# ViT block on one core: bias, token roots and swapped rotary product on GpSimd, narrower first image, three bank pairs, new orders

## The chip, the cores and the metric

The kernel runs on one core of a Trainium2 chip. The core has five engines that each follow a program of their own: TensorE (PE in the profile; its weight loads are PEld), VectorE (DVE), ScalarE (ACT), GpSimd (POOL) and SyncE (SP, which here issues DMAs). They wait for each other through semaphores. The metric is the device time of one execution in microseconds (us); less is better.

## The reference

Sixteen images of 96x96 are cut into 36 patches of 16x16x3 and embedded (768 to 256), a class token and positions are added: 16 x 37 = 592 rows of 256 numbers, all in float32. Then one attention layer (16 heads of 16, with a layer norm per head and rotary positions on q and k) and one gated feed-forward layer (hidden 768), each with a residual:

```python
h = _L0_tok_ref(x, W, b, cls_token, pos_embed)                # 16 x 37 x 256
h = h + attn(_layernorm(h))
h = h + ffn(_layernorm(h))

def attn(x):
    q, k, v = (x @ w_qkv.T) split in 3, 16 heads of 16
    q, k = layer_norm(q, q_gamma, q_beta), layer_norm(k, k_gamma, k_beta)      # over the 16 numbers of a head
    q, k = q * cos + rotate_half(q) * sin, k * cos + rotate_half(k) * sin
    return softmax(q @ k.T * D ** -0.5) @ v @ w_proj.T + b_proj                # per image, 37 keys

def ffn(x):
    return (silu(x @ wg.T) * (x @ wu.T)) @ wd.T                                # weights are integers / 127
```

## The kernel before

**Tiles.** The 592 rows are five tiles of tokens t = 0..4 (four of 128 rows and one of 80) up to q, k and v and again from the projection on; attention runs over eight pairs p = 0..7 of two images. The feed-forward layer runs over twelve units u = 0..11 (six blocks of 128 hidden numbers for each half of 296 rows), then over the five tiles again.

**Steps.** Each engine has a written order of steps; a word such as `qk2` is step `qk` for tile 2. Per tile: `patchA..E` embed (the five letters are the tiles, the digit is the chunk of the 768 inputs), `embed` takes mean and variance on VectorE, `centre` subtracts the mean on ScalarE, `norm` transposes on TensorE and copies on ScalarE, `qk` and `v` project. For q and k, ScalarE squares (`squares`, L463), VectorE makes the two rotary products `part_a` = x cos (L615) and `part_b` = swapped halves of x times sin (L618), sums the squares, `add` adds the parts (VectorE or GpSimd, L269), `rms` scales by the heads' roots (L628 to L643), `rope` transposes on TensorE and adds the rotated beta (L655). GpSimd cuts the keys of a pair into masked copies (`cut`, L277). Per pair: `score`, `top` (row maxima on VectorE), `shift`, `exp`, `probT` (transposes, copied by ScalarE, L506), `mix` (probabilities times values, L911), division, `attnT`, and per tile `proj`, the residual with new moments (`proj` on VectorE, L667), the root of the second norm, `rescale`, `renorm`. Then `ffn` (gate and up products), `gate` (Silu on ScalarE, L522), `up` (product on VectorE, L712), `hid` (split in two parts), `down` and `step`.

**The roots of the layer norms.** For each of the ten (tile, norm) pairs ScalarE guesses the root by Ln and Exp (L420, L423), GpSimd adds EPS to the variance (`lift`, L372), and VectorE takes one Newton step (L574, L580) and for the second norm the shift (L586). The step's sign makes `rstd` negative.

**The bias** of the projection enters on TensorE, as two more products with one row of ones at the front of `proj` (`bp_hi`, `bp_lo`).

**Widths.** A pair's two images take the PE's columns 0 to 63 and 64 to 127. The first is computed 64 columns wide, of which 37 are of use, the second 38: `WIDE = [64, TOK + 1]`. `score` and `mix` use these widths for every pair.

**Banks.** Gates go to PSUM banks 2 and 3 in turn, ups to 0 and 1. So `ffn2` waits until Silu of unit 0 has read bank 2:

```python
if u >= 2:
    pe.wait_ge(silu_made, u - 1)
split_product(ps[:, GATE_BANK[u % 2], 0:COLS],
```

**Queues.** SP issues the input loads and then stores and reads back the values (`store`, `spread`). GpSimd issues the three loads of the feed-forward weights between its own steps.

## Time and profile before

| | |
|---|---|
| median of three runs | 95.25 us (94.79 to 95.54) |
| the profiled execution | 94.33 us |
| its span, first to last instruction | 92.5 us |
| busy in the span: PE, PEld, DVE, ACT, POOL | 84.7, 67.0, 66.5, 53.3, 31.5 us |
| granted TensorE clock in the whole span | 1.00 (its upper level, 2.4 GHz) |

A busy share says how full an engine is; where the kernel is late is read from the chain of work that ended last, which is followed back from the last instruction, and from what ended each idle stretch of TensorE. Durations below are means of a group or single instructions of the timeline. Ends of matmuls are modelled, so for TensorE the distance between the starts of two steps says more than a duration.

### The profile page before, as it was taken

What the parts mean: (1) busy time and instruction counts of PE and PEld (TensorE: products, weight loads), DVE (VectorE), ACT (ScalarE), POOL (GpSimd) and SP (SyncE); (2) the same over time, 40 slices, a digit from 0 to 9 for tenths busy, and PEclk for the clock granted to TensorE, in tenths of its full rate; (3) what the DMA queues carried; (4) which work ended last, traced back from release to release, by engine and by line L of the source; (5) the groups of instructions that cost most, each with busy time, mean ns of one, the idle gap of its engine ahead of it and who ended that gap; (6) DMA issues with size and microseconds to landing.
All of it is one profiled execution on the core that took longest, in us unless ns stands there. A gap on an engine that the chain in (4) does not pass through costs nothing.

```text
span 92.5 us, 2155 instructions
## 1 busy us (share of the span) xinstructions
PE 84.7 (92%) x774; PEld 67.0 (72%) x774; DVE 66.5 (72%) x161; ACT 53.3 (58%) x136; POOL 31.5 (34%) x55
## 2 busy tenths in 40 slices
PE   3998979999999999999999999999993999999960
PEld 1368859385857564786788878787683999999950
DVE  2138979778969999999875987756774887548550
ACT  5467816575766648665632937677549965434400
POOL 6995019893199792059045200000000000000000
PEclk9999999999999999999999999999999999999999
DMA  1899980006956815152012100000000000011004
GB/s 34 277 374 392 391 289 0 7 0 175 393 184 141 306 34 141 27 141 49 9 52 60 33 7 0 0 0 7 0 0 0 0 0 0 7 57 60 0 0 149
DMA packets 6084, 8.78 MB, mean 95 GB/s; under 512 B 3003, under 2 KB 4499, under 8 KB 6074
## 3 DMA queue, kind: packets, MB, share of 16 engines
q1 hardware_dynamic: 5642, 6.29, 21.1%
q0 software_dynamic: 432, 2.36, 7.8%
q8 instruction: 6, 0.10, 0.5%
q14 instruction: 4, 0.03, 0.1%
HBM read 7.25 MB, written 1.39 MB: 93 GB/s over the span
## 4 chain that ended last, share of the span: by engine, by line
PE 69%; DMA 8%; DVE 7%; ACT 7%; SPq 3%; issue 2%; DVEq 0%; ACTq 0%
PE ps L736 45%; DMA xw_in<-in_xwT 8%; PE ps L911 7%; PE ps L863 6%; PE ps L889 3%; PE ps L829 3%; ACT xw_in L506 2%; SPq L290 2%; PE ps L794 2%; PE ps L876 2%; ACT L522 1%; DVE wqk_in L555 1%; PE ps L923 1%; DVE wqk_mean L553 1%; DVE xw_lo L544 1%
## 5 line engine op out<-in xcount | busy, mean ns | idle before, releaser
L277 POOL TENSOR_TENSOR k_heads<-qkT,mask 128x592 f32<-128x592 f32 x7 | 8.2, 1176 | 10.1 <-DVE qkT L655 10.1
L736 PE MATMUL ps<-wqk_in,lnT 128*128 128x512 f32 (+1 forms) x20 | 9.6, 600 | 0.1
L736 PE MATMUL ps<-xw_lo,xw_hi 128*128 128x256 f32 (+1 forms) x30 | 8.6, 295 | 0.9 <-DVE xw_lo L544 0.8
L736 PE MATMUL ps<-lnT_hi,wg 128*128 128x296 f32 x24 | 7.3, 317 | 1.5 <-ACT xw_in L522 1.5
L506 ACT COPY xw_in<-ps 120x306 f32<-120x306 f32 x16 | 5.8, 416 | 4.7 <-PE ps L889 4.6
L736 PE MATMUL ps<-xw_hi 128*128 128x256 f32 (+1 forms) x30 | 8.2, 306 | 0.0
L372 POOL TENSOR_SCALAR lift<-mv 128x1 f32<-128x1 f32 (+1 forms) x10 | 2.6, 260 | 16.6 <-DVE mv L564 16.5
L736 PE MATMUL ps<-xw_hi,xw_lo 128*128 128x256 f32 (+1 forms) x30 | 8.1, 280 | 0.0
L494 ACT ACTIVATE xw_in<-ps 102x592 f32<-102x592 f32 x8 | 5.5, 684 | 4.5 <-PE ps L876 4.5
L544 DVE TENSOR_TENSOR xw_lo<-xw_in,xw_hi 128x848 fp32r<-128x848 f32 x6 | 6.3, 1042 | 2.4 <-ACT xw_hi L414 2.3
L911 PEld LDWEIGHTS ps<-v_rep,xw_in 120*64 120x64 f32 (+1 forms) x192 | 6.2, 125 | 1.8 <-ACT xw_in L506 1.1
L694 DVE TENSOR_TENSOR xw_lo<-xw_in,xw_hi 128x296 fp32r<-128x296 f32 x12 | 5.5, 459 | 2.5 <-ACT xw_hi L513 2.5
L911 PE MATMUL ps<-v_rep,xw_in 120*64 120x54 f32 (+1 forms) x192 | 7.0, 216 | 0.4 <-ACT xw_in L506 0.2
L712 DVE SCALAR_TENSOR_TENSOR xw_in<-ps,xw_in 128x296 f32<-128x296 f32 x12 | 5.6, 464 | 2.5 <-ACT xw_in L522 1.7
L736 PE MATMUL ps<-wd,xw_hi 128*128 128x256 f32 (+1 forms) x30 | 7.3, 280 | 0.0
L736 PE MATMUL ps<-wd,xw_lo 128*128 128x256 f32 (+1 forms) x30 | 7.3, 281 | 0.0
L522 ACT ACTIVATE xw_in<-ps 128x296 f32<-128x296 f32 x12 | 4.9, 417 | 4.1 <-PE ps L736 4.0
L677 DVE TENSOR_REDUCE top<-ps 102x16 fp32r<-102x592 f32 x8 | 6.2, 772 | 1.1 <-PE ps L863 1.0
L736 PE MATMUL ps<-lnT_lo,wg 128*128 128x296 f32 x24 | 6.9, 299 | 0.0
L736 PE MATMUL ps<-lnT_hi,wu 128*128 128x296 f32 x24 | 6.9, 299 | 0.0
L736 PE MATMUL ps<-lnT_lo,wu 128*128 128x296 f32 x24 | 6.8, 298 | 0.0
L736 PEld LDWEIGHTS ps<-xw_lo,xw_hi 128*128 128x128 f32 (+1 forms) x30 | 5.4, 180 | 1.8 <-DVE xw_lo L544 1.8
(105 smaller groups left out, 229.4 us busy)
## 6 DMA issues: line engine op xcount, KB each, us to landing
xw_in<-in_xwT SPq DMA_DIRECT2D x6, 424.0 KB, 5.6
v_rep<-v_dram SPq DMA_DIRECT2D x24, 33.8 KB
wg<-in_wgT POOLq DMA_DIRECT2D x1, 768.0 KB, 5.1
wu<-in_wuT POOLq DMA_DIRECT2D x1, 768.0 KB, 6.2
wd<-in_wdT POOLq DMA_DIRECT2D x1, 768.0 KB, 5.1
v_dram<-v_tok SPq DMA_DIRECT2D x4, 162.0 KB, 3.5
wqk_in<-in_wqkT SPq DMA_DIRECT2D x1, 512.0 KB, 7.9
out<-h SPq DMA_DIRECT2D x4, 128.0 KB, 1.8
```

What stands on the lines that cost most here:

```text
L277: engine.tensor_tensor(out=k_heads[:, p % K_RING], in0=kT[:, :, None, 2 * p * TOK:2 * (p + 1) * TOK].broadcast_to([P, KD, HALF_HEADS, 2 * ...
L494: nc.scalar.activation(prob[0:ROWS, p % 2, :].rearrange("p (c h k) -> p c h k", c=KD, k=VROW)[:, :, :, 0:TOK], s[:, :, :, 0:TOK], ACT.Exp) ...
L506: nc.scalar.copy(probT[0:REP * VROW, p % 2, 3 * i:3 * i + 3, :], ps[0:REP * VROW, PT_BANK + i, 0:3 * ROWS].rearrange("p (g n) -> p g n", g ...
L522: nc.scalar.activation(silu[:, u % 2, :], ps[:, GATE_BANK[u % 2], 0:COLS], ACT.Silu, scale=CODE_SCALE).then_inc(silu_made, 1)
L544: nc.vector.tensor_tensor(out=xw_lo[:, k, :], in0=xw_in[:, k, :], in1=xw_hi[:, k, :].bitcast(f32), op=ALU.subtract).then_inc(patch_lo, 1)
L677: nc.vector.tensor_reduce(tops, s, AX.X, ALU.max).then_inc(topped, 1)
L694: nc.vector.tensor_tensor(out=hid_lo[:, j, cols], in0=hid[:, u % 2, :], in1=hid_hi[:, j, cols].bitcast(f32), op=ALU.subtract).then_inc(hid ...
L712: nc.vector.scalar_tensor_tensor(out=hid[:, u % 2, :], in0=ps[:, UP_BANK[u % 2], 0:COLS], scalar=CODE_SCALE, in1=silu[:, u % 2, :], op0=AL ...
L736: m = nc.tensor.matmul(dst, lhs, rhs, start=first and i == 0, stop=last and i == len(steps) - 1)
L829: m = nc.tensor.transpose(ps[:, VT_BANK, w * n:(w + 1) * n], qk[0:n, t % 2, w * P:(w + 1) * P], ident[0:n, 0:n])
L863: m = nc.tensor.matmul(dst[:, :, 0:TOK], qT[rows, c, a:a + WIDE[j]], k_heads[rows, p % K_RING, c, :, j * TOK:(j + 1) * TOK], start=c == 0, ...
L911: m = nc.tensor.matmul(ps[q, MIX_BANK, cols], probT[0:REP * VROW, p % 2, g, q], v, start=True, stop=True)
```

## The change

1. `swap` on GpSimd makes `part_b` (the product with the swapped halves). GpSimd does not read PSUM, so ScalarE first copies q and k to SBUF (`qk_raw`), ahead of its squares. VectorE keeps only `part_a`.
2. The roots: `root` and `reroot` on GpSimd take lift, power -0.5 and, for the second norm, shift. The guesses of ScalarE and the Newton steps of VectorE are gone. The root is now positive, so signs move into copies that were there.
3. The bias: a table of 128 x 256 is loaded, and GpSimd adds it to `h0` (`bias`, 128x256 per tile). The two products with the row of ones leave `proj`.
4. The first image of a pair is 38 columns wide in `score` and `mix`, save in pair 0.
5. The first three units have bank pairs of their own: gates 2, 3, 4 and ups 0, 1, 5; from unit 3 on two pairs are used in turn.
6. New orders on PE, ACT, DVE and POOL.

```diff
-                steps = [(one_row[:, 0:n], bp_hi[:]), (one_row[:, 0:n], bp_lo[:])] + [(attnT[:, c, a:a + n], wp_in[:, c, :]) for c in range(KD)]
+                steps = [(attnT[:, c, a:a + n], wp_in[:, c, :]) for c in range(KD)]
...
+            def token_root(which, t):
...
+                nc.gpsimd.tensor_scalar(lift[0:n, i:i + 1], mv[0:n, which, t, 1:2], EPS, None, ALU.add).then_inc(lifted, 1)
+                pool.wait_ge(lifted, i + 1)
...
+                nc.gpsimd.tensor_tensor(out=rstd[0:n, i:i + 1], in0=lift[0:n, i:i + 1], in1=consts[0:n, 0:1], op=ALU.pow
+                                        ).then_inc(rstd_made, 1)
+                if which == 1:
+                    pool.wait_ge(rstd_made, i + 1)
+                    nc.gpsimd.tensor_scalar(shift[0:n, i:i + 1], mv[0:n, 1, t, 0:1], rstd[0:n, i:i + 1], -1.0, ALU.mult,
+                                            ALU.mult).then_inc(shift_made, 1)
...
+            def add_bias(t):
...
+                nc.gpsimd.tensor_tensor(out=h0[0:n, t, :], in0=h0[0:n, t, :], in1=bp_in[0:n, :], op=ALU.add
+                                        ).then_inc(biased, 1)
...
+            def swap_parts(t):
...
+                pool.wait_ge(qk_kept, t + 1)
+                if t >= 2:
+                    pool.wait_ge(parts_added[t - 2], 1)
...
+                nc.gpsimd.tensor_tensor(
+                    out=part_b[0:n, t % 2, :].rearrange(halves, w=2, h=HEADS, s=2),
+                    in0=qk_raw[0:n, t % 2, :].rearrange(halves, w=2, h=HEADS, s=2)[:, :, :, ::-1, :],
...
+                nc.scalar.copy(qk_raw[0:n, t % 2, :], ps[0:n, QK_BANK, :]).then_inc(qk_kept, 1)
                 nc.scalar.activation(square[0:n, t % 2, :], ps[0:n, QK_BANK, :], ACT.Square
...
-                        q = slice(64 * j, 64 * j + WIDE[j])
+                        q = slice(64 * j, 64 * j + (WIDE[j] if p == 0 else WIDE[1]))
...
+        def gate_bank(u):
+            return (2, 3, 4)[u] if u < 3 else (3, 2)[u % 2]
...
-                if u >= 2:
-                    pe.wait_ge(silu_made, u - 1)
...
+                if u == 2:
+                    pe.wait_ge(attn_made, PAIRS)
+                    pe.wait_ge(attnT_kept, PAIRS)
+                if u >= 3:
+                    pe.wait_ge(silu_made, bank_before(u) + 1)
...
-renorm0 rescale1 mix6 proj2 renewton2 rescale2 mix7 renorm1 proj3 renorm2 proj4 renewton3 rescale3 up0
+top7 renorm0 proj2 mix6 renorm1 mix7 renorm2 proj3 up0 proj4 hid0 up1 renorm3 up2 hid1 up3 hid2 renorm4
```

The new orders at three places, first TensorE from the projection of tile 3 to the first gate products. `wp_in,attnT` is a projection, `ident,xw_in` the transposes of the second norm, `ident,attn` those of attention, `wg` gate and `wu` up products. Before:

```order
L736 MATMUL ps<-bp_hi,one_row 128x256
L736 MATMUL ps<-bp_lo,one_row 128x256
L736 MATMUL ps<-wp_in,attnT 128x256 x2
L923 MATMUL ps<-ident,attn 128x102 x2
L794 MATMUL ps<-ident,xw_in 128x128 x2
L736 MATMUL ps<-bp_hi,one_row 80x256
L736 MATMUL ps<-bp_lo,one_row 80x256
L736 MATMUL ps<-wp_in,attnT 80x256 x2
L736 MATMUL ps<-lnT_hi,wg 128x296
L736 MATMUL ps<-lnT_lo,wg 128x296
```

Of the change (attention's result is now in the room named `xw_in`, so the row of L918 is its transposes):

```order
L789 MATMUL ps<-ident,xw_in 128x128 x2
L731 MATMUL ps<-wp_in,attnT 128x256 x2
L918 MATMUL ps<-ident,xw_in 128x102 x2
L731 MATMUL ps<-lnT_hi,wg 128x296
L731 MATMUL ps<-lnT_lo,wg 128x296
L731 MATMUL ps<-lnT_hi,wg 128x296
L731 MATMUL ps<-lnT_lo,wg 128x296
L731 MATMUL ps<-lnT_hi,wu 128x296
L731 MATMUL ps<-lnT_lo,wu 128x296
L731 MATMUL ps<-lnT_hi,wu 128x296
L731 MATMUL ps<-lnT_lo,wu 128x296
L731 MATMUL ps<-wp_in,attnT 80x256 x2
```

The last projection moved behind the first unit, and the four bias products of these two tiles are gone.

Second, ScalarE at the same place. `lnT_hi` is the copy of a transposed tile, `xw_in<-x,shift,rstd` a rescale, `xw_in<-ps 128x296` a gate. Before:

```order
L454 ACTIVATE lnT_hi<-ps 128x2x128
L420 ACTIVATE log_var<-mv,consts 128x1
L423 ACTIVATE guess<-log_var,consts 128x1
L420 ACTIVATE log_var<-mv,consts 80x1
L423 ACTIVATE guess<-log_var,consts 80x1
L522 ACT_TABLE_LOAD
L522 ACTIVATE xw_in<-ps 128x296 x2
L429 ACTIVATE xw_in<-x,shift,rstd 128x256
```

Of the change:

```order
L475 ACTIVATE lnT_hi<-ps 128x2x128
L523 COPY attnT<-ps 128x2x74
L546 ACT_TABLE_LOAD
L546 ACTIVATE xw_in<-ps 128x296
L537 CAST xw_hi<-xw_in 128x296
L449 ACTIVATE xw_in<-x,shift,rstd 128x256
L546 ACTIVATE xw_in<-ps 128x296 x2
```

The table load and the first gate stand no longer behind the guesses for tiles 3 and 4.

Third, GpSimd in the opening, from the heads' epsilon of tile 0 on. Before:

```order
L378 TENSOR_SCALAR head_eps<-mv 128x1
L372 TENSOR_SCALAR lift<-mv 128x1 x2
L378 TENSOR_SCALAR head_eps<-mv 128x1 x2
L365 COPY beta_all<-betaT 128x1184
L396 DMA wg<-in_wgT 128x1536
L372 TENSOR_SCALAR lift<-mv 128x1
L396 DMA wu<-in_wuT 128x1536
L269 TENSOR_TENSOR part_a<-part_a,part_b 128x512
L277 TENSOR_TENSOR k_heads<-qkT,mask 128x592
```

Of the change:

```order
L397 TENSOR_SCALAR head_eps<-mv 128x1
L382 TENSOR_SCALAR lift<-mv 128x1
L386 TENSOR_TENSOR rstd<-lift,consts 128x1
L397 TENSOR_SCALAR head_eps<-mv 128x1
L382 TENSOR_SCALAR lift<-mv 128x1
L386 TENSOR_TENSOR rstd<-lift,consts 128x1
L414 TENSOR_TENSOR part_b<-qk_raw,rope_b 128x512
L375 COPY beta_all<-betaT 128x1184
L414 TENSOR_TENSOR part_b<-qk_raw,rope_b 128x512
L288 TENSOR_TENSOR k_heads<-qkT,mask 128x592
L280 TENSOR_TENSOR part_a<-part_a,part_b 128x512
L426 DMA wg<-in_wgT 128x1536
```

Two roots and a swap stand ahead of the copy of beta, a second swap ahead of the first cut, and the weight loads come later.

## Rows read from the trace of the kernel before

**Rows 1.** The page, busy time, share of the span and instructions of each engine.

```profile
PE 84.7 (92%) x774; PEld 67.0 (72%) x774; DVE 66.5 (72%) x161; ACT 53.3 (58%) x136; POOL 31.5 (34%) x55
```

**Rows 2.** Stretches: length, busy PE, PEld, DVE, ACT, POOL (instructions), clock, DMA, GB/s.

```profile
16.60:38.80 22.20, 21.87 (x160) 14.10 (x160) 19.36 (x50) 15.23 (x45) 13.61 (x25) 1.00 0.47 145
38.80:67.00 28.20, 27.80 (x373) 21.98 (x371) 22.21 (x60) 16.40 (x46) 7.17 (x9) 1.00 0.13 31
67.00:71.00 4.00, 2.52 (x18) 2.29 (x17) 1.90 (x7) 2.60 (x6) 0.21 (x1) 1.00 0.00 0
```

**Rows 3.** The chain that ended last, at the first units: start, us, what.

```profile
67.22 0.43 DVE x L667
...
68.98 1.28 ACT L522
...
70.27 0.43 ACT xw_in L522
...
70.83 1.33 PE ps L736 x8
```

**Rows 4.** Timeline of PE, the wait ahead of unit 2.

```profile
70.83 0.37 PE L736 MATMUL ps<-lnT_hi,wg 128*128 128x296 f32 x1 [1.48 <-ACT xw_in L522]
```

**Rows 5.** Timeline of PE: projection of tile 1 and the step behind it.

```profile
54.23 0.38 PE L736 MATMUL ps<-bp_hi,one_row 1*128 1x256 f32 x1
...
54.65 1.13 PE L736 MATMUL ps<-wp_in,attnT 128*128 128x256 f32 x4
...
55.43 0.61 PE L876 MATMUL ps<-top,minus_ident 102*102 102x304 f32 x2
```

**Rows 6.** Groups with shapes apart: mix weight loads and score matmuls, both widths.

```profile
L911 PEld LDWEIGHTS ps<-v_rep,xw_in 120*64 120x64 f32 x96 | 6.2, 137 | 1.8 <-ACT xw_in L506 1.1 <-issue 0.4
L911 PEld LDWEIGHTS ps<-v_rep,xw_in 120*38 120x38 f32 x96 | 5.2, 113 | 0.0
...
L863 PE MATMUL ps<-k_heads,qkT 64*64 64x148 f32 x64 | 5.8, 298 | 0.2 <-ACT xw_in L494 0.2
L863 PE MATMUL ps<-k_heads,qkT 64*38 64x148 f32 x64 | 5.7, 294 | 0.0
```

**Rows 7.** The chain that ended last: the last patch split, first q/k, one mix.

```profile
11.84 1.05 DVE xw_lo L544
...
15.26 1.24 DVE wqk_in L555
...
16.63 3.72 PE ps L736 x13
...
56.22 0.80 PE ps L911 x19
```

**Rows 8.** Groups: parts and sums, cuts, lifts, guesses, squares (busy, mean ns, idle before).

```profile
L277 POOL TENSOR_TENSOR k_heads<-qkT,mask 128x592 f32<-128x592 f32 x7 | 8.2, 1176 | 10.1 <-DVE qkT L655 10.1
...
L269 POOL TENSOR_TENSOR part_a<-part_a,part_b 128x512 f32<-128x512 f32 (+1 forms) x3 | 3.8, 1270 | 3.6 <-DVE part_b L618 3.5
...
L618 DVE TENSOR_TENSOR part_b<-ps,rope_b 128x512 f32<-128x512 f32 (+1 forms) x5 | 3.4, 681 | 0.0
...
L463 ACT ACTIVATE square<-ps 128x512 f32<-128x512 f32 (+1 forms) x5 | 3.0, 595 | 1.6 <-PE ps L736 1.6
L420 ACT ACTIVATE log_var<-mv,consts 128x1 f32<-128x1 f32 (+1 forms) x10 | 3.0, 297 | 3.3 <-DVE mv L564 3.1
...
L372 POOL TENSOR_SCALAR lift<-mv 128x1 f32<-128x1 f32 (+1 forms) x10 | 2.6, 260 | 16.6 <-DVE mv L564 16.5
```

**Rows 9.** Timeline: two places where VectorE and GpSimd worked together.

```profile
28.23 0.69 DVE L643 TENSOR_TENSOR qk<-part_a,hrstd 128x512 f32<-128x512 f32 x1
28.30 0.67 POOL L378 TENSOR_SCALAR head_eps<-mv 128x1 f32<-128x1 f32 x1
...
42.60 1.26 POOL L269 TENSOR_TENSOR part_a<-part_a,part_b 80x512 f32<-80x512 f32 x1
...
43.53 0.38 DVE L628 TENSOR_TENSOR hnewton<-hguess 80x32 f32<-80x32 f32 x1
```

More of the change, by code:

```diff
@@ L169, in build @@
         stats, mv = sb("stats", [P, 2, NT, 6]), sb("mv", [P, 2, NT, 2])
-        log_var, guess, newton, rstd, shift, lift = (
-            sb(name, [P, 2 * NT]) for name in ("log_var", "guess", "newton", "rstd", "shift", "lift"))
+        rstd, shift, lift = (
+            sb(name, [P, 2 * NT]) for name in ("rstd", "shift", "lift"))
         head_eps = sb("head_eps", [P, NT])
-        consts = sb("consts", [P, 3])
+        consts = sb("consts", [P, 2])
         lnT = sb("lnT", [P, KD, T])
@@ L197, in build @@
         ln = x_room[:, room:room + NT * DIM].rearrange("p (t n) -> p t n", t=NT)
+        room += NT * DIM
+        attn = x_room[:, room:room + 2 * DIM].rearrange("p (u h d) -> p u h d", u=2, d=HD)
         silu = x_room[:, 0:T].rearrange("p (u n) -> p u n", u=2)
@@ L366, in spread_beta @@
                                       ).then_inc(beta_made, 1)
-            def lift_variance(which, t):
+            def token_root(which, t):
                 n, i = TILES[t][1], which * NT + t
@@ L398, in _ @@
             steps = {"add": lambda t: add_parts(pool, nc.gpsimd, t), "cut": lambda p: cut_heads(pool, nc.gpsimd, p),
-                     "beta": lambda _: spread_beta(), "bias": lambda _: split_bias(), "load": load_ffn,
-                     "lift": lambda t: lift_variance(0, t), "headeps": lift_heads, "relift": lambda t: lift_variance(1, t)}
+                     "beta": lambda _: spread_beta(), "swap": swap_parts, "bias": add_bias, "load": load_ffn,
+                     "root": lambda t: token_root(0, t), "headeps": lift_heads, "reroot": lambda t: token_root(1, t)}
             for stage, i in POOL_ORDER:
@@ L725, in _ @@
                      "top": take_top, "mix": normalise, "proj": residual,
-                     "renewton": lambda t: norm_scale(1, t), "rescale": norm_shift, "renorm": lnT_lower,
+                     "renorm": lnT_lower,
                      "up": hidden, "hid": hidden_lower, "down": result}
```

171 lines of the change are left out of this document (71 added, 100 removed).

## Prediction

> **What bounds the kernel now.** I read the busy shares first. TensorE is busy 84.7 of 92.5 us, VectorE 66.5, ScalarE 53.3, GpSimd 31.5 [rows 1]. So the first question for each edit is what it takes off TensorE or off a wait of TensorE. The table by stretch says where such waits are: in 16.6 to 38.8 us TensorE lacks 0.33 us, in 38.8 to 67 another 0.40, and in 67 to 71 it lacks 1.48 of 4.00 [rows 2]. The body is thus a full TensorE with nearly no holes, and there is one hole. The chain of waits tells whose hole it is: residual of tile 4 on VectorE, moments, guess on ScalarE, then the table load for Silu of 1.28, the first gate of 0.43, and only then unit 2 on TensorE at 70.83 [rows 3]. The timeline puts 1.48 us of idle there down to the gate (L522) [rows 4]. In the opening the chain goes over the splitting of the patches and the centring of wqk on VectorE, which starts at 15.26, lasts 1.24, and releases the first q/k product at 16.63 [rows 7]; the change touches none of those two.
>
> **The change, part by part.** *Bias off TensorE.* In projection 1 the bias products start at 54.23 and the first real product at 54.65, so 0.42 us pass; the whole projection takes 1.20 to the next step [rows 5]. Some of the 0.42 may be the switch from one kind of product to the other, which another step before it would then pay. Unit 2's eight products of 296 columns take 1.33 [rows 3], that is 0.166 each and 0.14 for 256 columns, so two are worth at least 0.29. Bounds 0.29 and 0.42; I take 0.33, nearer the lower since a switch is always left. Five projections: -1.65 (bounds -1.45 and -2.1). GpSimd does the sum in SBUF with 128x256, half of the 1.27 us of a 128x512 sum [rows 8]: 0.65, five times, and the residual of tile t waits for it. These stand among the cuts and between the second norm's roots, where GpSimd has room: it works 7.17 of 28.2 us there [rows 2]. Cost nothing; without that cover 0.65 each.
>
> *38 columns.* A mix takes 0.80 on the chain [rows 7]. It is 24 pairs of load and product in two column strips that run beside each other. Its loads cost 137 ns at 64 columns and 113 at 38 [rows 6]. If the wider strip sets the length and goes by its loads, a mix falls to 0.80 x 113/137 = 0.66. Seven mixes: -0.98; the other bound is 0, if something both widths share sets it. I take -0.9, since the products at 54 columns or less are short work against such loads. Scores get nothing: their products take 298 and 294 ns at the two widths [rows 6], as they go by the 148 moving columns.
>
> *Three bank pairs, no guesses ahead of the table load.* Unit 2 no longer needs the gate, the table load stands right behind the last `attnT` copy, and the last projection lies between units 0 and 1, so its residual, root and rescale have two more units to finish in. Take that together: the 1.48 us [rows 4] go. What is late next is unit 3, which needs Silu 0 and its product: load 1.28, gate 0.43 and a product on VectorE of about the same, some 2.2 us in all, against a projection and two units of at least 1.33 each [rows 3]. So nothing takes its place: -1.5 (bound 0 to -1.5).
>
> *Roots.* ScalarE loses 20 guesses of 0.30, some 5.9 us, and gains five copies of q and k; those are like the squares, 0.595 [rows 8], 3.0 us. VectorE loses five `part_b` of 0.68 [rows 8] and 25 small steps. Neither sets the pace, so that is worth nothing by itself; it makes room. The power on GpSimd stands in no row. The nearest is the lift of 128x1, 0.26 [rows 8]; the far one is a full cut, 1.18 [rows 8]. I take 0.35, since for one column what counts is the start of the instruction, whichever function it is. At that price the new chain (lift 0.26, power 0.35, shift 0.26) is shorter than guess, guess, Newton, root and shift.
>
> *Swap on GpSimd.* 1.27 us as for the sum of the same shape, against 0.68 on VectorE [rows 8]; the copy of 0.595 stands ahead of it and of the squares. In the opening and the body I walked the new orders with these durations. From the end of a q/k product to finished sums it was square 0.60, part_a, part_b and squares' sum 0.68 each, before the add; now it is copy 0.60, square 0.60, part_a and sum 0.68 each on one side, copy and swap 1.87 on the other, so the sides are equal and the chain is hardly longer. But GpSimd is now in use for 5 x 1.27 + 5 x 0.65 + 10 x 0.35 = 13 us more, most of it between 17 and 50 us.
>
> *Working at the same time.* Two places show what it does [rows 9]. A head epsilon of 128x1 (a lift of that size takes 0.26 on average [rows 8]) started at 28.30 under a VectorE product with both inputs in SBUF (28.23 to 28.92) and took 0.67, ending at 28.97; and a step of 80x32 on VectorE (L628) began at 43.53 under a GpSimd sum that ended at 43.86 and took 0.38. Each time the later one ended just behind the earlier one. So a swap holds up VectorE steps that read two operands from SBUF (heads' roots, scaling, add), by up to 1.27 us, and is held up by them. Walking the orders I find four such meetings: add 0 with the copy of beta, the roots of tile 1 with add 1, those of tile 2 with swap 3, add 3 with cut 4. Each is worth 0 to 1.27; mean 0.6, 2.4 us in sum. TensorE doesn't lose all of it, because it has patches, values or the other pair's steps in between, and once late by 0.5 us it meets the next one with that slack. I take +0.9 on TensorE (bounds 0 and 3.0). The Trainium skill (SBUF — State Buffer, Who interferes with whom) says that a VectorE instruction with two SBUF inputs and a GpSimd one that reads SBUF exclude each other, the later one waiting in full. By that rule the trace agrees, with the 0.67 and the 0.38 us, and it speaks against this change. The skill's engine selection (GPSIMD Engine Reference, Engine selection) would keep a two-input elementwise step off GpSimd, about twice as slow; here it is 1.27 against 0.68, and the sum above already has it.
>
> *Orders in the opening.* Counted in the orders, 14 chunk steps of patches lay ahead of the first q/k product and now 12.7 (the fill of TensorE while the patches were still being split is less). 1.3 steps of three products by 0.14: +0.5, done later on a full TensorE (bounds 0.3 and 0.7).
>
> **Sum.** -1.65 - 0.9 - 1.5 + 0.9 + 0.5 = -2.65. The profiled execution took 94.33, so 91.7 for one like it; it was 0.9 below the median of the three runs, 95.25. The median becomes 92.6. The outer sums of the bounds are -5 and +2; not all ends meet.
>
> **The rivals.** *A, forecast:* TensorE loses its bias, strips and hole, and new waits take a third back: 91.7 to 93.5 us. *B, the waits stay hidden:* orders with slack absorb every meeting, +0.9 becomes 0 and a mix and a projection save their far bounds: 95.25 - 4.0 = 91.2. For it: VectorE and ScalarE have room [rows 1]. Against: already now 0.7 us are lost in the body with GpSimd much emptier [rows 2]. *C, GpSimd takes it back:* swap, add and cut follow each other on one engine, 1.27 + 1.27 + 1.18 per tile, in front of scaling and of the next score. If TensorE pays the full 3.0 for these instead of 0.9, 92.6 + 2.1 = 94.7, no change by measure. For it: the opening is where VectorE was 19.4 of 22.2 us busy and GpSimd 13.6 [rows 2], and swaps 0 to 3 all fall there. *D, slower:* the power on GpSimd is a long routine. Ten of them; two stand ahead of swap 0 and hold the first tile, one ahead of swap 2, two between cuts 3 and 5, and one before each rescale. At 1.18 us instead of 0.35 about three of the ten show on TensorE, +2.5, 95.1. Above some 1.5 us each it is slower than before by over 1%: with 2 us, 3 x 1.65 = +5, 97.6. For it: no row shows this function. Against: the ten lifts of the same shape take 0.26 on average [rows 8].
>
> **How the numbers follow.** A 0.58, B 0.17, C 0.16, D 0.09. Likeliest time 92.6. The range is that of A with B's side and most of C's: 90.9 to 94.8, leaving out D and the ends. A measurement of this kernel tells about 1% from no change, so faster means under 94.3. A and B are faster (0.75), C in four of ten cases (0.06): 0.81. Same: the rest of C and part of D, 0.11. Slower: 0.08.
>
> **What would show it.** Right: projections of about 0.87 from start to next step; mixes of about 0.66; no wait ahead of unit 2, and unit 3 following on; power below 0.5. The swap at about 1.27, and instructions of L639 that last longer than 0.69 under GpSimd. Wrong: mixes still at 0.80 (then +0.9); waits of TensorE for `rope`, `score` or the transposes of the second norm above 2 us in sum (C); power rows near or above 1 us (D); or a hole that only moved, at unit 3 or 5, behind the crowd of rescale, renorm and gate on ScalarE.

## The result and the profile after

| | before | after |
|---|---|---|
| median | 95.02 us (94.73 to 95.54) | 90.72 us (89.61 to 92.0, four runs) |
| the profiled execution, its span | 94.33, 92.5 us | 91.32, 89.5 us |
| mean granted TensorE clock there | 1.00 | 0.98 |

The ratio is 0.945, with an interval of 0.940 to 0.950; ratios, here and below, leave out executions that were over 1.5% longer than the fastest of their kernel. The forecast was 92.6 with a range of 90.9 to 94.8: the direction was right, the kernel gained 4.3 us instead of 2.65, and the time lies 0.2 us below the range. Of the four runs the two at full clock took 90.12 and 89.61 us, the two with a mean clock of 0.98 and 0.96 took 91.32 and 92.0. That spread is itself a result, told below.

First the page after, busy shares, then its TensorE row and its clock row in 40 slices of 2.2 us:

```profile
PE 81.6 (91%) x764; PEld 66.1 (74%) x764; DVE 60.0 (67%) x131; ACT 50.6 (57%) x121; POOL 47.9 (54%) x75
...
PE   3998658999999999999999999998999999999960
...
PEclk9999997599999999999999999999999999999999
```

TensorE lost 3.1 busy us against [rows 1], VectorE 6.5, and GpSimd went from 31.5 to 47.9. The clock row is new: 7 and 5 in slices 7 and 8.

The costliest groups after, the three new kinds of work among them (line, engine, operation, count, busy, mean ns):

```profile
L414 POOL TENSOR_TENSOR part_b<-qk_raw,rope_b 128x512 f32<-128x512 f32 x4 | 5.2, 1301 | 2.9 <-ACT qk_raw L486 2.9
...
L386 POOL TENSOR_TENSOR rstd<-lift,consts 128x1 f32<-128x1 f32 x8 | 5.0, 631 | 0.7
...
L405 POOL TENSOR_TENSOR h<-h,bp_in 128x256 f32<-128x256 f32 x4 | 2.9, 732 | 0.0
L639 DVE TENSOR_TENSOR qk<-part_a,hrstd 128x512 f32<-128x512 f32 x4 | 2.8, 692 | 0.1
```

The swap is 1.30 (forecast 1.27), the bias 0.73 (0.65), the power 0.63 on average (0.35), 0.54 to 0.58 each but for one of 1.08, which began beside VectorE's add 3. The scaling (L639) keeps its 0.69: in these orders no swap stands on it.

TensorE around the first units, timeline (start, us, engine, line, tiles), which answers to [rows 3, 4]:

```profile
63.62 1.03 PE L731 MATMUL ps<-wp_in,attnT 128*128 128x256 f32 x4
...
64.72 0.41 PE L731 MATMUL ps<-lnT_hi,wg 128*128 128x296 f32 x1
...
65.92 1.03 PE L731 MATMUL ps<-wp_in,attnT 128*80 128x256 f32 x4
...
67.87 0.30 PE L731 MATMUL ps<-lnT_hi,wg 128*128 128x296 f32 x1
```

No row has a wait. Unit 2 follows unit 1 at 67.87, where before 1.48 us were lost. The projection and the step behind it answer to [rows 5], here with projection 0:

```profile
48.01 1.05 PE L731 MATMUL ps<-wp_in,attnT 128*128 128x256 f32 x4
48.71 0.61 PE L871 MATMUL ps<-top,minus_ident 102*102 102x304 f32 x2
49.43 0.73 PE L906 MATMUL ps<-v_rep,xw_in 120*38 120x54 f32 x24
50.09 1.09 PE L731 MATMUL ps<-wv_in,lnT 128*80 128x256 f32 x4
```

This projection takes 0.70 from its start to the next step (48.01 to 48.71), where projections 0 and 1 took 1.21 each; the five take 0.76 on average (0.67 to 0.87) instead of 1.26, and the forecast had 0.87. The mix takes 0.66 (49.43 to 50.09) instead of 0.80 [rows 7].

And the opening on TensorE, where the clock fell:

```profile
13.95 0.38 PE L731 MATMUL ps<-xw_lo,xw_hi 128*128 128x256 f32 x1 [0.44 <-DVE xw_lo L567]
14.17 0.28 PE L731 MATMUL ps<-xw_hi,xw_lo 128*128 128x256 f32 x1
14.29 0.36 PE L731 MATMUL ps<-xw_hi 128*128 128x256 f32 x1
14.44 0.42 PE L731 MATMUL ps<-xw_lo,xw_hi 128*128 128x256 f32 x1
14.65 0.41 PE L731 MATMUL ps<-xw_hi,xw_lo 128*128 128x256 f32 x1
...
19.42 1.88 PE L731 MATMUL ps<-wqk_in,lnT 128*128 128x512 f32 x4
```

After several short waits for the split of the patches each product takes 0.21 us from start to start (14.44 to 14.65) instead of 0.12 (14.17 to 14.29): the lower level of the clock, 1.2 GHz, for 3.4 us. The first q/k product came at 19.42 us; before at 16.63 [rows 7].

### The profile page after: what moved, and what is told of

Same layout as the page of the kernel before. It is cut to its first block, busy times and chain, and to the rows that moved or that the text cites. A ratio compares the mean times of both kernels' runs of the same rounds, so it can differ in the third digit from the quotient of the medians.

```text
span 89.5 us, 2111 instructions
## 1 busy us (share of the span) xinstructions
PE 81.6 (91%) x764; PEld 66.1 (74%) x764; DVE 60.0 (67%) x131; ACT 50.6 (57%) x121; POOL 47.9 (54%) x75
## 4 chain that ended last, share of the span: by engine, by line
PE 72%; DVE 8%; DMA 8%; ACT 5%; SPq 2%; issue 2%; DVEq 0%; ACTq 0%
PE ps L731 47%; DMA xw_in<-in_xwT 8%; PE ps L858 6%; PE ps L906 6%; PE ps L884 5%; DVE xw_lo L567 4%; PE ps L824 3%; PE ps L789 2%; PE ps L871 2%; ACT xw_in L530 2%; DVE part_a L280 1%; SPq L301 1%; PE ps L918 1%; ACT xw_hi L444 1%; DVE h L696 1%
## 5 line engine op out<-in xcount | busy, mean ns | idle before, releaser
L731 PE MATMUL ps<-xw_lo,xw_hi 128*128 128x256 f32 (+1 forms) x30 | 9.4, 322 | 2.5 <-DVE xw_lo L567 2.5
L731 PE MATMUL ps<-xw_hi 128*128 128x256 f32 (+1 forms) x30 | 9.4, 345 | 0.2 <-ACT xw_hi L444 0.2
L731 PEld LDWEIGHTS ps<-xw_lo,xw_hi 128*128 128x128 f32 (+1 forms) x30 | 6.2, 207 | 3.8 <-DVE xw_lo L567 3.5
L731 PE MATMUL ps<-xw_hi,xw_lo 128*128 128x256 f32 (+1 forms) x30 | 8.8, 303 | 0.0
L414 POOL TENSOR_TENSOR part_b<-qk_raw,rope_b 128x512 f32<-128x512 f32 (+1 forms) x5 | 6.5, 1303 | 3.0 <-ACT qk_raw L486 2.9
L537 ACT CAST xw_hi<-xw_in 128x296 fp32r<-128x296 f32 x12 | 5.3, 438 | 4.5 <-DVE xw_in L707 4.5
L444 ACT CAST xw_hi<-xw_in 128x848 fp32r<-128x848 f32 x6 | 5.4, 900 | 3.2 <-DMA xw_in<-in_xwT 3.2
L906 PEld LDWEIGHTS ps<-v_rep,xw_in 120*38 120x38 f32 (+1 forms) x192 | 5.2, 115 | 2.0 <-ACT xw_in L530 1.2
```

The lines of the kernel that those rows point to most:

```text
L414: nc.gpsimd.tensor_tensor(out=part_b[0:n, t % 2, :].rearrange(halves, w=2, h=HEADS, s=2), in0=qk_raw[0:n, t % 2, :].rearrange(halves, w=2, ...
L444: nc.scalar.copy(xw_hi[:, k, :], xw_in[:, k, :]).then_inc(patch_hi, 1)
L537: nc.scalar.copy(hid_hi[:, j, half * COLS:(half + 1) * COLS], hid[:, u % 2, :]).then_inc(hid_hi_made, 1)
L731: m = nc.tensor.matmul(dst, lhs, rhs, start=first and i == 0, stop=last and i == len(steps) - 1)
L906: m = nc.tensor.matmul(ps[q, MIX_BANK, cols], probT[0:REP * VROW, p % 2, g, q], v, start=True, stop=True)
```

## The experiments

They are called e1 to e12 below, in their order. In each I give beside the median "the body": from the start of the transposes of tile 0 (`rope0`) to the start of the last step of the down product (`step5`) on TensorE, read from the trace. It leaves the opening out, and with it the clock. It is 63.92 us before and 59.21 after, in the profiled run of each. Intervals are of the ratio to the kernel before.

**The changed kernel again.**

> The changed kernel as it is, to have its time and its granted clock beside the next three. In its first profile TensorE waited for the patch splits, ran from 14.2 to 17.7 us at half clock, and reached the first q/k product at 19.2 us; before it was 16.6 with the clock at 1.00 throughout. Theory GATE (the thin opening order lets TensorE idle and its clock falls in some executions): some executions again have a clock of 0.96 to 0.98 and are 1 to 2 us longer, 91 to 92 us against 89.6 to 90.1. Rival CHANCE (the low clock was a matter of that chip): all at 1.00, 89.6 to 90.1.

90.79 us (89.91 to 91.73), ratio 0.949 (0.941 to 0.957). Three of four executions had a mean clock of 0.96 to 0.98, and the fourth, at 1.00, took 89.91. The clock row of its profile:

```profile
PEclk9999985899999999999999999999999999999997
```

The fall is there again, one slice earlier. It does not come in every execution: over all kernels of this study with the changed kernel's order in TensorE's opening, 8 of 30 executions have a mean clock below 0.99 (5 of them among the 8 of the changed kernel itself), with the opening filled as in the next experiment 1 of 20, and with the opening of the kernel before 1 of 58. Against 1 of 58 the 8 of 30 are clear of chance; against 1 of 20 they are not quite.

**Filling TensorE in the opening.**

```diff
-patchA2 patchA3 patchA4 patchA5 patchB2 patchB3 patchB4 patchC2 patchC3 patchC4 norm0 patchB5 patchE0 qk0
-norm1 patchC5 v0 patchD2 patchD3 patchD4 qk1 patchD5 patchE1 rope0 norm2 patchE2 patchE3 v1 qk2 score0
+patchA2 patchD2 patchA3 patchC2 patchA4 patchA5 patchB2 patchB3 patchB4 patchC3 patchC4 norm0 patchB5 patchE0 qk0
+norm1 patchC5 v0 patchD3 patchD4 qk1 patchD5 patchE1 rope0 norm2 patchE2 patchE3 v1 qk2 score0
```

> The changed kernel with two patch steps of tiles 3 and 2 (chunk 2) put back between the first steps of tile 0, where the kernel before had them, and nothing else. GATE: TensorE has work while the splits are made, the clock stays at 1.00 in every execution, the first q/k product comes some 0.6 us earlier: 89.1 to 89.8, and no long executions. Rival DATA (the late landing of the patches, not the order, sets the opening): the first q/k product and the spread of times as in the changed kernel.

91.26 us, ratio 0.956 (0.952 to 0.959), no faster than the changed kernel. One of four executions had a mean clock of 0.98 and took 93.96. In the profile the clock stayed up and the first q/k product came at 17.21, 2.2 us earlier, but `rope0` at 25.95 only 0.4 earlier. Three views of it: what TensorE waited for, VectorE, GpSimd.

```profile
PE ps L824 <- DVE qk L639: 2.1, 1, 2.1
```

```profile
21.91 1.56 DVE L280 TENSOR_TENSOR part_a<-part_a,part_b 128x512 f32<-128x512 f32 x1 [0.29 <-POOL part_b L414]
...
23.89 1.28 DVE L633 SCALAR_TENSOR_TENSOR hrstd<-hnewton,hguess 128x32 f32<-128x32 f32 x1
```

```profile
21.74 1.17 POOL L375 COPY beta_all<-betaT 128x1184 f32<-128x1184 f32 x1
23.82 1.30 POOL L414 TENSOR_TENSOR part_b<-qk_raw,rope_b 128x512 f32<-128x512 f32 x1 [0.91 <-ACT qk_raw L486]
```

The sum of the parts of tile 0 (both inputs in SBUF) began under GpSimd's copy of beta, and took 1.56 instead of 0.69: 0.56 behind the end of the copy. A root step of 0.19 began 0.07 behind the start of swap 1 and took 1.28, to just past its end. Those are the meetings of the prediction. By the Trainium skill (SBUF — State Buffer, Who interferes with whom) such pairs of instructions exclude each other in full; with these two pairs the trace agrees. So the meetings are real. In the changed kernel's own profile add 0 met the copy too (1.30 us), and TensorE, late by the lower clock, did not wait for it.

**The bias back on TensorE.**

```diff
+                steps = [(one_row[:, 0:n], bp_hi[:]), (one_row[:, 0:n], bp_lo[:])] + [(attnT[:, c, a:a + n], wp_in[:, c, :]) for c in range(KD)]
-                steps = [(attnT[:, c, a:a + n], wp_in[:, c, :]) for c in range(KD)]
```

> The changed kernel with the two bias products back ahead of each projection and no bias sums on GpSimd. The prediction gave the bias 0.33 us a projection, 1.65 in all. The first trace suggests more: projections went from 1.26 to 0.80 us, 2.3 in all. Theory FULL (a pair of bias products costs 0.42 to 0.46 and nothing hides it): 2.1 to 2.3 us slower than the changed kernel, about 92.0. Prediction's size: 1.65 slower, 91.5. Rival SLACK (projections wait for attention anyway): under 1.0 slower.

93.13 us (92.99 to 93.41), ratio 0.977 (0.974 to 0.980); body 62.55, 3.34 longer. The five projections take 0.51, 0.54, 0.51, 0.52 and 0.46 more, and four steps beside them 0.1 more each: 2.9 in all. The rest is a wait of 0.4 to 0.5 for a cut on GpSimd, where the splitting of the bias stood again. Projection 1:

```profile
56.45 0.38 PE L736 MATMUL ps<-bp_hi,one_row 1*128 1x256 f32 x1
...
56.88 1.13 PE L736 MATMUL ps<-wp_in,attnT 128*128 128x256 f32 x4
```

The pair costs 0.43 before the first real product (56.45 to 56.88), and the real products behind it take 0.11 more than without it, 0.54 in all. My 0.33 took a switch off; without the pair there is none left to pay.

**Two bank pairs in the changed kernel.**

```diff
-            return (2, 3, 4)[u] if u < 3 else (3, 2)[u % 2]
+            return (2, 3)[u % 2]
```

> The changed kernel with two bank pairs for gates and ups from the first unit on, orders and the rest as changed. The prediction gave 1.5 us to bank pairs and roots together. Theory ROOTS (the hole went because the table load and the first gate no longer stand behind the guesses of tiles 3 and 4, and because a projection lies between units 0 and 1): 0 to 0.3 us slower than the changed kernel, TensorE waits at unit 2 under 0.3. Rival BANKS (the third pair fills the hole): 1.0 to 1.5 slower, with a wait at unit 2 for the gate.

90.0 us, ratio 0.943 (0.940 to 0.946), body 59.21: nothing changes. (One execution, with a mean clock of 0.95, took 95.96.) What TensorE waited for in it, behind the 1.4 us of the start:

```profile
PE ps L824 <- DVE qk L639: 0.6, 1, 0.6
PE ps L731 <- DVE xw_lo L567: 0.4, 1, 0.4
PE ps L906 <- ACT xw_in L530: 0.2, 1, 0.2
```

No wait for a gate (L546), so the third bank pair bought nothing in these orders. With the bias back (above) or the swapped product back (below) there is no such wait either; that leaves the order and the missing guesses, which no run separates.

The 0.6 for the scaling (L639) is a new wait. Add 0 met GpSimd's copy of beta, the first of the four meetings in the prediction, and took 1.56 instead of 0.68. The swap of tile 1, for its part, began 0.12 behind the scaling of tile 0 (24.13 to 24.82) and took 1.74 instead of 1.30:

```profile
21.92 1.56 DVE L280 TENSOR_TENSOR part_a<-part_a,part_b 128x512 f32<-128x512 f32 x1
```

```profile
24.25 1.74 POOL L414 TENSOR_TENSOR part_b<-qk_raw,rope_b 128x512 f32<-128x512 f32 x1 [1.32 <-ACT qk_raw L486]
```

The mean clock of this profile is 1.00 and the first q/k product comes at 17.44, so I also use it below as the changed kernel at full clock. The mean hides one thing:

```profile
9.27 0.41 PE L731 MATMUL ps<-xw_lo,xw_hi 128*128 128x256 f32 x1
9.48 0.41 PE L731 MATMUL ps<-xw_hi,xw_lo 128*128 128x256 f32 x1
```

Until 10.3 us its products stand 0.21 apart, as at the lower level, and from 10.71 on 0.12. So do those of six more profiles (bias on TensorE, 64 columns, swap on VectorE, beta on VectorE, part a late with and without the filling), up to 10.1 to 10.7 us, while the other seven stand 0.12 apart from 6 to 7 us on. In the changed opening the clock fell again in both profiles in which it had risen early (the changed kernel and its repeat) and in none of the five in which it rose late. In those two TensorE had run ahead of the splits and waited four and three times (0.42 to 0.69 us each); in the five it was still busy with the first chunks and waited once or twice (0.17 to 0.44). That fits the waits as the cause of the fall, and would say why only some executions show it, but seven profiles are few, and nothing here sets the time of the first rise.

**64 columns again.**

```diff
-                        q = slice(64 * j, 64 * j + (WIDE[j] if p == 0 else WIDE[1]))
+                        q = slice(64 * j, 64 * j + WIDE[j])
```

> The changed kernel with the first image 64 columns wide in every pair again. Theory LOADS (a mix is set by the weight loads of its wider column strip): mixes of pairs 1 to 7 take 0.80 instead of 0.66 us, seven times, and scores stay at 0.65: 0.9 to 1.0 slower than the changed kernel, the stretch from the first transposes of q and k to the last product 60.2 us instead of 59.2. Rival HIDDEN (mixes wait for the probabilities' copies anyway): under 0.3 slower.

90.47 us, ratio 0.953 (0.950 to 0.956), body 59.85, 0.64 longer. Mixes 1 to 5 go back from 0.66 to 0.80, while 6 and 7 take 0.84 from start to next step at either width: what stands behind them is not ready sooner. Its weight loads take 138 and 114 ns at the two widths, as in [rows 6].

**The swapped product back on VectorE.** The changed orders stay; the copy on ScalarE and the five swaps on GpSimd go (its first order row is shown).

```diff
+                nc.vector.tensor_tensor(out=b.rearrange("p w h (s d) -> p w h s d", s=2),
-                nc.scalar.copy(qk_raw[0:n, t % 2, :], ps[0:n, QK_BANK, :]).then_inc(qk_kept, 1)
-headeps0 root0 headeps1 root1 swap0 beta0 swap1 cut0 add1 load0 headeps2 root2 swap2 cut1 cut2 add2
+headeps0 root0 headeps1 root1 beta0 cut0 add1 load0 headeps2 root2 cut1 cut2 add2
```

> The changed kernel with the product of swapped halves back on VectorE from PSUM, without the copies of q and k on ScalarE and without swap on GpSimd; orders else as changed. Theory COVER (the prediction: the move is worth nothing in the body, TensorE sets the pace there with either, and in the opening it costs): body within 0.3 us of 59.2, first transposes of q and k 0.5 to 1.2 us sooner after the first q/k product, so the same time or up to 1 us less than the changed kernel. Rival NEEDED (without the move VectorE becomes late and its meetings hold scores and transposes): 0.5 to 2 us slower, with waits of TensorE for VectorE in the body.

92.85 us, ratio 0.976 (0.972 to 0.981), body 62.09, 2.9 longer. TensorE waits 1.5 us for the scaling, in two places, 0.4 for a `part_b` and 0.2 for a division. The first of the two, on VectorE and on TensorE:

```profile
37.14 0.68 DVE L616 TENSOR_TENSOR part_b<-ps,rope_b 128x512 f32<-128x512 f32 x1
...
38.89 0.69 DVE L641 TENSOR_TENSOR qk<-part_a,hrstd 128x512 f32<-128x512 f32 x1
```

```profile
39.63 0.66 PE L826 MATMUL ps<-ident,qk 128*128 128x128 f32 x4 [0.79 <-DVE qk L641]
```

The `part_b` of the next tile stands ahead of the roots and the scaling of this one, and TensorE waits for the scaling: VectorE's 0.68 is on the path, through its order. I had said of the swap that VectorE does not set the pace, so that taking it off is worth nothing by itself. In the changed orders it is worth 2.9. This does not say that the move alone, in the old orders, brings 2.9: the kernel before has `part_b` on VectorE and only 0.4 us of waits of TensorE between `rope0` and the first units, so the new orders need the move rather than gain by it. The move alone was not tried.

**Three bank pairs alone, in the kernel before.**

```diff
-        GATE_BANK, UP_BANK = [2, 3], [0, 1]
+            return (2, 3, 4)[u] if u < 3 else (3, 2)[u % 2]
```

> The kernel before with three bank pairs for units 0 to 2 and nothing else: guesses still stand ahead of the table load. ROOTS (what made the hole is the late rescale, root and table load, not the bank): the wait only moves from unit 2 to the transposes of tile 3 or to unit 3, 0 to 0.7 us less than before. BANKS: the hole of 1.5 us is gone, 1.2 to 1.5 less.

94.62 us over ten runs, ratio 0.9963 (0.9934 to 0.9991). The hole moves by one unit and keeps most of its size:

```profile
72.23 0.44 PE L803 MATMUL ps<-ident,xw_in 128*128 128x128 f32 x2 [1.10 <-ACT xw_in L438]
```

Unit 2 runs on, then TensorE waits 1.10 for the rescale of tile 3 on ScalarE, which stands behind the same table load and gates. Of the three edits the prediction took together, the banks alone give 0.4, and in the changed kernel nothing.

**Beta on VectorE, swap 0 ahead of root 1, and the filled opening.** A repair of the meetings in the filled kernel.

```diff
-embed0 centre0 embed1 embed2 parts0 squares0 add0 rootms0 rms0 embed3 rope0 parts1 squares1 rootms1 rms1
+embed0 centre0 embed1 beta0 embed2 parts0 squares0 add0 rootms0 rms0 embed3 rope0 parts1 squares1 rootms1 rms1
-headeps0 root0 headeps1 root1 swap0 beta0 swap1 cut0 add1 load0 headeps2 root2 swap2 cut1 cut2 add2
+headeps0 root0 swap0 headeps1 root1 swap1 cut0 add1 load0 headeps2 root2 swap2 cut1 cut2 add2
```

> The changed kernel with two patch steps put back into the opening (as in the run of that name), the copy of beta moved from GpSimd to VectorE, into its idle time ahead of tile 2's moments, and swap 0 ahead of tile 1's root on GpSimd. In the run with the patch steps alone, add 0 took 1.56 us instead of 0.68 beside the copy of beta, the heads' root of tile 0 took 1.28 instead of 0.19 beside swap 1, and TensorE waited 2.13 us for the scaled q and k. Theory PORT (a two-operand step on VectorE and a step on GpSimd that reads SBUF exclude each other, the later one waits in full): both go, the wait falls below 0.6, 1.3 to 1.9 us less than with the patch steps alone, about 89.2. Rival CHAIN (the copy of q and k, swap, add and roots are themselves too long for the opening): the wait stays above 1.2 and the time within 0.5 of the run with the patch steps alone, 91.

89.89 us (89.6 to 90.4), ratio 0.948 (0.944 to 0.952). `rope0` came at 23.79, 2.2 earlier than with filling alone, and without a wait. The body grew to 60.42, 1.2 longer. GpSimd, VectorE and TensorE at that place:

```profile
42.65 0.64 POOL L421 DMA_DIRECT2D wd<-in_wdT  x1
43.31 1.32 POOL L409 TENSOR_TENSOR part_b<-qk_raw,rope_b 80x512 f32<-80x512 f32 x1
```

```profile
42.85 2.33 DVE L634 TENSOR_TENSOR qk<-part_a,hrstd 128x512 f32<-128x512 f32 x1
```

```profile
45.24 0.66 PE L824 MATMUL ps<-ident,qk 128*128 128x128 f32 x4 [0.76 <-DVE qk L634]
```

A scaling of 0.69 took 2.33, past the end of swap 4, though it had started 0.46 ahead of the swap. One gain upstream moved two engines against each other and made a new meeting 20 us later.

**Part a of tile 4 behind the scaling of tile 3.** One exchange on VectorE, on top of the last kernel.

```diff
-mix1 parts4 rms3 squares4 top4 rope3 mix2 proj0 rootms4 mix3 rms4 top5 rope4 mix4 top6 mix5 cut7 proj1
+mix1 rms3 parts4 squares4 top4 rope3 mix2 proj0 rootms4 mix3 rms4 top5 rope4 mix4 top6 mix5 cut7 proj1
```

> e8_beta_on_vector with one exchange on VectorE: part_a of tile 4 goes behind the scaling of tile 3 (L634) instead of ahead of it. In e8 that scaling started at 42.85, under GpSimd's issue of the wd load (42.65 to 43.29), was overtaken by swap 4 (43.31 to 44.63), took 2.33 us instead of 0.69 and left TensorE idle for 0.76 at rope 3. PORT, my theory of the loss: the scaling now starts at about 42.2, ahead of both, takes 0.69, rope 3 has no wait, the body from rope 0 to step 5 falls from 60.4 to 59.3, the median is 88.8 to 89.2, ratio near 0.937. Rival ORDER (the body of e8 is longer for another reason, the weight loads or cuts that come earlier against the pairs' steps): the body stays at 60.2 or more and the median at 89.7 to 90.1 even with a scaling of 0.69.

89.03 us (88.57 to 89.12), ratio 0.937 (0.934 to 0.939), and the body is 59.22, to 0.01 that of the changed kernel. VectorE and GpSimd at the same place:

```profile
42.67 0.69 DVE L634 TENSOR_TENSOR qk<-part_a,hrstd 128x512 f32<-128x512 f32 x1
43.28 0.68 DVE L611 TENSOR_TENSOR part_a<-ps,rope_a 80x512 f32<-80x512 f32 x1
```

```profile
43.73 1.32 POOL L409 TENSOR_TENSOR part_b<-qk_raw,rope_b 80x512 f32<-80x512 f32 x1
```

The scaling ends before the swap begins, and TensorE waits no more for it; `part_a`, with one input in PSUM, keeps its 0.68 under it. This is the fastest version, below both kernels, with every run inside 0.6 us.

**The load of wd moved away.** On top of that, `load2` ahead of swap 3 in GpSimd's order.

```diff
-headeps3 load1 headeps4 swap3 bias0 cut3 root3 cut4 root4 load2 swap4 add4 cut5 reroot0 bias1 cut6 bias2
+headeps3 load1 headeps4 load2 swap3 bias0 cut3 root3 cut4 root4 swap4 add4 cut5 reroot0 bias1 cut6 bias2
```

> e9_parts_late with GpSimd's issue of the wd load moved ahead of swap 3, away from the scaling of tile 3. It tells whether that issue (0.64 us on GpSimd) holds VectorE's two-input steps, as the start of the 2.33 us in e8 under it suggests. If it does, a two-input VectorE step beside the issue at its new place (about 36.4 to 37.1) takes 0.2 to 0.6 longer than its kind. If it does not, none is longer, and the time is that of e9_parts_late within 0.3 us, minus or plus what swaps 3 and 4 shift (swap 3 later by 0.64, swap 4 earlier by as much). Expected: 88.8 to 89.5, ratio 0.935 to 0.945.

89.25 us, ratio 0.941 (0.938 to 0.944), and its profile has a wait of 0.3 for a cut that came later. No two-input VectorE step met the issue at its new place, so whether an issue on GpSimd holds them is not answered here. Other traces have such cases. In e8 itself the scalings of tiles 1 and 2 began under the issues of wg (28.24, issue 27.59 to 28.38) and of wu (35.61, issue 35.03 to 35.67) and took 0.69 each. In the kernel before, a sum of the same size began 0.21 us into the issue of wu, as the lost scaling did into that of wd (0.20), and kept its 0.68:

```profile
20.96 0.58 POOL L396 DMA_DIRECT2D wu<-in_wuT  x1
```

```profile
21.17 0.68 DVE L269 TENSOR_TENSOR part_a<-part_a,part_b 128x512 f32<-128x512 f32 x1
```

So an issue alone does not hold a two-input step. In e8 alone a swap followed the issue well inside the scaling; at the two other places in e8 it was a short head epsilon, and that one waited. The Trainium skill (SBUF — State Buffer, SBUF: two separate sides) gives the port pair that the two engines share to whichever instruction starts first, for its whole length. The swap of tile 1 in e4 agrees (it began 0.12 behind the scaling and took 1.74 instead of 1.30); the scaling at 42.85 does not. Why it lost with a start 0.46 us ahead of the swap stays open.

**The same without the filling.** Beta on VectorE, swap 0 early and part a late, with TensorE's order of the changed kernel.

> e9_parts_late with the opening of the changed kernel on TensorE: two patch steps less ahead of the first q/k product (patchC2 and patchD2 back at the places of the changed kernel). It separates the filling from the other edits. GATE (filling keeps TensorE at its upper clock and costs nothing): the granted clock falls in part of the executions, the first q/k product comes at 17.2 with the full clock and at 18.5 to 19.3 without, and the median is 0.3 to 1.0 above e9_parts_late, with a wider spread. Rival THIN (two patch steps less on the way to the first q/k product are a gain where the clock stays up): 0.2 to 0.5 below it, 88.4 to 88.8.

90.42 us (89.23 to 90.95), ratio 0.945 (0.941 to 0.950), spread as widely as the changed kernel. The profiled run, at 90.71 one of three between 90.67 and 90.95 that the ratio leaves out, had the full clock and its first q/k product at 17.50, like e9's 17.57, but this row in the body:

```profile
48.87 0.73 PE L906 MATMUL ps<-v_rep,xw_in 120*38 120x54 f32 x24 [1.64 <-issue]
```

Without that wait its body is 60.84 - 1.64 = 59.20, that of e9. The profile names no releaser. This mix reads values that come back by DMA, and the DMA engines were busy until 48 us; but they were so in e9 too (0.86 of 47 to 48 us), where the same mix began at 47.26 without a wait. The cause stays open. Only one run of six had a clock under 0.99, so GATE is not borne out: the median lies 1.4 above e9, more than forecast, and the other three executions, 0.9 above it by their median (89.89), were not profiled. What the filling is worth is thus not separated from this wait.

**The bias alone, in the kernel before.**

```diff
-cut1 headeps4 add2 cut2 cut3 cut4 add4 cut5 cut6 relift0 relift1 relift2 relift3 relift4
+cut1 headeps4 add2 cut2 bias0 bias1 bias2 cut3 cut4 add4 bias3 cut5 bias4 cut6 relift0 relift1 relift2 relift3 relift4
-                steps = [(one_row[:, 0:n], bp_hi[:]), (one_row[:, 0:n], bp_lo[:])] + [(attnT[:, c, a:a + n], wp_in[:, c, :]) for c in range(KD)]
+                steps = [(attnT[:, c, a:a + n], wp_in[:, c, :]) for c in range(KD)]
```

> The kernel before with the bias alone changed: GpSimd adds a 128x256 table to h0 (bias 0 to 2 after add 2, ahead of the third cut, where GpSimd waited 5.1 us; 3 and 4 around the sixth cut), and the two products with one row are gone. Nothing else. e3 put the bias back into the changed kernel and cost 2.9 us of the body, with a wait for a cut mixed in. SWITCH (a product of one row costs 0.5 us per projection and 0.1 in the step next to it, 0.58 in all, whatever the orders are): each projection falls from 1.20 to 0.70, the body by 2.9 us, the median to 92.1 to 92.6, ratio near 0.97. FORECAST (0.33 per projection, the rest stays): the body falls by 1.65, median 93.3 to 93.6, ratio near 0.983. If the changed orders are what let the engines use the time, the projections fall and waits of TensorE elsewhere take it back: the sum of waits grows by 1 us or more and the median stays above 93.8.

93.63 us (93.3 to 94.04), ratio 0.984 (0.980 to 0.988), body 62.56, 1.36 shorter. Projections 0, 1 and 2 fall by 0.51, 0.51 and 0.46, as SWITCH says; 3 and 4 fall by 0.07 and 0.10, where TensorE then waits for something else (0.2 for a division behind projection 3; the hole ahead of unit 2 stays, with 1.3). And the three sums on GpSimd were not free:

```profile
35.85 2.09 POOL L383 TENSOR_TENSOR h<-h,bp_in 128x256 f32<-128x256 f32 x3
```

```profile
36.28 0.34 DVE L624 TENSOR_TENSOR hnewton<-hguess 128x32 f32<-128x32 f32 x1
36.66 0.65 DVE L626 SCALAR_TENSOR_TENSOR hnewton<-ssum,head_eps,hnewton 128x32 f32<-128x32 f32 x1
...
38.63 0.18 DVE L624 TENSOR_TENSOR hnewton<-hguess 128x32 f32<-128x32 f32 x1
38.85 0.25 DVE L626 SCALAR_TENSOR_TENSOR hnewton<-ssum,head_eps,hnewton 128x32 f32<-128x32 f32 x1
```

```profile
41.07 0.40 PE L917 MATMUL ps<-ident,attn 102*128 102x102 f32 x2 [0.44 <-DVE attn L681]
```

The same steps take 0.34 and 0.65 under the sums and 0.18 and 0.25 beyond them, and the third of the roots' steps (37.42) 0.57 instead of 0.19. The roots came 1 us late and TensorE stood 0.44 us at 41.07. The median lands on FORECAST's, 93.6, with a wrong mechanism: what a projection saves is larger than I said, and the rest is given back in waits.

## Why the prediction was right and wrong

Both profiles at full clock, the stretch from the first q/k product to TensorE's last: before, then e4 (two bank pairs; length, busy time of PE, PEld, DVE, ACT, POOL).

```profile
16.63:89.49 72.86, 70.65 (x690) 56.56 (x690) 55.60 (x148) 43.99 (x122) 20.95 (x35) 1.00 0.21 60
```

```profile
17.44:84.96 67.52, 66.29 (x686) 54.52 (x684) 49.18 (x117) 42.06 (x110) 37.71 (x56) 1.00 0.23 65
```

5.34 us less. Adding up the start-to-start times of TensorE's steps by kind: projections -2.49, `ffn` -1.63, mixes -0.57, patches +1.32, and -1.8 spread over `probT` (0.55), `qk` (0.51), `renorm` (0.29), `shift`, `v` and `norm`. The last 0.2 lie in `attnT`, `rope` and `score`. Of the patches' 1.32, 0.63 is the new wait ahead of `rope0`, and 0.40 is a shift of the count between `patchD5` and `qk1`, which loses 0.41; 0.3 is left for the patches themselves, and 0.1 of the gain for `qk`.

The forecast failed at the sizes of its terms: the bias was priced far too low, and a row of smaller steps was put at nothing.

- **Bias: the term that failed.** The step "I take 0.33 [...] since a switch is always left" is wrong, and so is its upper bound of 0.42. Between real products the pair costs 0.51 and 0.1 in a step beside it; in the changed orders the five bring 2.9 instead of 1.65 (e3). In the old orders they bring 1.4 to 1.5 (e12): three projections save their 0.5, two save 0.1, and 0.4 goes back into a wait because the sums met the roots. So the term depends on what stands behind each projection and on where the sums stand, which the prediction did not ask. The far bound, -2.1, had been rated as an end of the range; the truth was beyond it.
- **Smaller steps: put at nothing, worth -1.2.** `probT`, `renorm`, `shift`, `v`, `norm` and the rest save 1.2 beside the 0.4 of them that belong to the bias. The prediction gave them no term and no reason, and no run here shows which edit saves them.
- **"New waits +0.9": 0.6 came.** Of the four meetings, add 0 with the copy of beta came and costs TensorE 0.63 at `rope0` (e4); the root of tile 1 behind add 1 came (0.60 instead of 0.18 us, at 28.20) and costs it nothing; the other two did not come. Behind `rope0` TensorE's only wait is the 0.2 that was there before. The mechanism was right: e2, e8 and e12 show steps held for 0.9, 1.1, 1.6 and 0.4 us where the two engines meet. But I walked the orders with durations that were each some tenths off (power 0.35 instead of 0.56, projections 0.87 instead of 0.76), and e8 against e9 shows that a few tenths decide whether a meeting takes place. That the sum came near is in part luck.
- **The swap "worth nothing by itself".** As a gain of its own it may stand, since the kernel before waited only 0.4 us in its body. It fails as an account of the new orders: without the move the scaling is late for TensorE there (e6: 2.9 us). I read VectorE's 72% of the span as slack, though the roots and the scaling of each tile stand in line behind the next tile's parts.
- **The hole ahead of unit 2: right in size, -1.5 against -1.63 for all of `ffn`.** Three edits stood in one term: the banks contribute nothing (e4); the order and the missing guesses are left, and were not separated.
- **38 columns: right in kind.** 0.14 per mix as forecast, but in five of seven only, 0.6 in sum instead of 0.9 (e5).
- **Power: 0.56 when nothing holds it**, 0.21 above my value and far from rival D's 1.18. D is out: nothing waits for it.
- **Opening orders: +0.3 for the patches instead of +0.5, and a price nobody had on the list.** The first q/k product comes 0.8 later in e4 than in the profile of the kernel before (17.44 against 16.63). But with the kernel before's order in the opening it came at 17.33 and 17.27 as well (e7, e12), so the order accounts for 0.1 to 0.2 of that and the spread between executions for the rest. The clock is the price: in two of four runs, and three of four in e1, its mean lay below 0.99, and in the two of them that were profiled it stood at its lower level for 3.4 us. The first q/k product then comes 2.0 later (19.42 against 17.44) and `rope0` 1.5 (26.37 against 24.88), since e4 waits 0.63 there; the spans are 89.5 and 88.0.

In sum: the terms by the runs are bias -2.9, `ffn` -1.6, smaller steps -1.2, columns -0.6, the wait +0.6, patches +0.3, together -5.4 for the 5.34 read above. With 0.8 for the later start that gives the two spans, 92.5 and 88.0. The kernel before's profiled execution was 0.7 below its median, though; by the medians, 95.02 and 89.9 for the two executions at full clock, the gain is 5.1. The lower clock gives 0.9 of it back in the median of all four. Against the forecast, bias (1.25) and smaller steps (1.2) are missing, the waits, the patches and the hole give 0.6 more, and the columns 0.3 less: at full clock the time is 1.0 under the range. That the median lies only 0.2 under it is luck, by a loss of clock that the prediction did not have. Its outer sum was also added up wrongly: -2.1 - 0.98 - 1.5 + 0.3 is -4.3 and not -5, so the range ended about where the far bounds end together, and two of the true terms had no bound that held them.

## What to carry to other kernels

A cheap product in the middle of real ones is priced by the distance between the steps on either side, with and without it, and then by what is ready behind it: the same edit was worth 2.9 us in one set of orders and 1.4 in another. When work goes to GpSimd, list VectorE's steps with two SBUF inputs on the path and put them ahead of GpSimd's long instruction, not beside it; after any edit upstream, look again, since the meeting moves (e8, then e9 with one exchange for 0.9 us). Don't starve TensorE in small steps early on: the waits are short (0.4 to 0.7 us each), the lower clock that came behind them was not (3.4 us). And compare more than one profile of an opening: the first q/k product moved by 0.7 us between executions with the same opening.
